# Attention over user histories: the first two layers in 64x32 instead of 64x64 tensor-engine tiles

### Which function is being tuned?

```python
B, S, D = (512, 200, 64); H1, H2 = (80, 40)
tgt = jnp.concatenate([target_emb per step, pos_emb], axis=-1) @ proj_w + proj_b
din = jnp.concatenate([tgt, seq, tgt - seq, tgt * seq], axis=-1)
h = sigmoid(din @ w1 + b1)             # 256 -> 80
h = sigmoid(h @ w2 + b2)               # 80 -> 40
score = jnp.where(mask == 0, -1e9, (h @ w3 + b3)[..., 0])
attn = jax.nn.softmax(score, axis=-1)
return jnp.einsum('bs,bsd->bd', attn, seq)
```

### What was edited?

In `layer1_first` and `layer2_first` each matmul is split in two along its output partitions. Each of the two takes 32 columns of the same weights, the same moving data, and writes 32 partitions of the same bank. Eight matmuls per `x` fill the array where four did; the matmul count of these two functions doubles (400 to 800 and 200 to 400). Nothing else differs.

```diff
 (layer1_first)
                     for k in range(2):
                         for i in range(2):
                             half = slice(i * D, (i + 1) * D)
-                            last = nc.tensor.matmul(pA[k * HALF:(k + 1) * HALF, i * 512:(i + 1) * 512], w[half, :],
-                                                    x(2 * u + k)[half, :], start=(x is x1), stop=(x is x2))
+                            for v in range(2):
+                                rows_of_it = slice(k * HALF + v * TILE, k * HALF + (v + 1) * TILE)
+                                last = nc.tensor.matmul(pA[rows_of_it, i * 512:(i + 1) * 512],
+                                                        w[half, v * TILE:(v + 1) * TILE], x(2 * u + k)[half, :],
+                                                        start=(x is x1), stop=(x is x2))
 (layer2_first)
                     for i in range(2):
                         for r in range(2):
                             half = slice(r * HALF, (r + 1) * HALF)
-                            nc.tensor.matmul(pL2[2 * k + r][i * HALF:(i + 1) * HALF, :], w2A[half, :],
-                                             HidA[u % NZA][half, i, :], start=True, stop=False)
+                            for v in range(2):
+                                units = slice(i * HALF + v * TILE, i * HALF + (v + 1) * TILE)
+                                nc.tensor.matmul(pL2[2 * k + r][units, :], w2A[half, v * TILE:(v + 1) * TILE],
+                                                 HidA[u % NZA][half, i, :], start=True, stop=False)
```

### What did one profiled run look like?

How to read it: one execution, slowest core, us unless ns; L and a number is a source line. 1 busy time by engine, 2 the same in 40 slices (tenths; PEclk the granted TensorE clock), 3 DMA queues, 4 the chain that set the end, 5 groups by cost and what they waited for, 6 DMA issues and landing times.

```text
span 272.6 us, 5786 instructions
## 1 busy us (share of the span) xinstructions
PE 263.0 (96%) x2230; PEld 88.6 (32%) x2230; DVE 224.7 (82%) x317; ACT 157.5 (58%) x267; POOL 204.1 (75%) x142
## 2 busy tenths in 40 slices
PE   7999799999999999999999999999999999999884
PEld 4673233232323322332323233223223323232252
DVE  2839999699699698896996996997979969956794
ACT  2413478556754774775576557648656855677611
POOL 8760000079899899899899898998998998989470
PEclk9999999999999999999999999999999999999999
DMA  6999999999999999799899999999989998960401
GB/s 108 176 197 153 176 161 222 261 145 310 185 173 305 180 161 329 125 167 331 136 149 338 150 182 317 167 256 240 160 265 217 156 333 136 367 268 0 154 2 22
DMA packets 212515, 53.71 MB, mean 197 GB/s; under 512 B 205144, under 2 KB 205704, under 8 KB 212488
## 3 DMA queue, kind: packets, MB, share of 16 engines
q1 hardware_dynamic: 208112, 52.31, 87.5%
q10 hardware_dynamic: 3800, 0.48, 1.1%
q0 software_dynamic: 576, 0.56, 1.0%
HBM read 53.20 MB, written 0.13 MB: 196 GB/s over the span
## 4 chain that ended last, share of the span: by engine, by line
PE 92%; DVE 4%; issue 2%; ACT 1%; POOL 0%; POOLq 0%; ACTq 0%
PE pA L454 33%; PE pB L464 16%; PE pL L480 15%; PE pL L487 10%; PE pB L501 7%; PE pA L383 3%; PE pL L508 2%; PE pL L529 1%; DVE X L685 1%; PE pT L394 1%; PE pL L423 1%; ACT G L325 1%; DVE mix_v L769 1%; DVE HidA L822 0%; PE pL L383 0%
## 5 line engine op out<-in xcount | busy, mean ns | idle before, releaser
L662 POOL TENSOR_TENSOR mix<-mix 128x520 f32<-128x520 f32 (+5 forms) x48 | 95.6, 1991 | 4.5
L316 ACT ACTIVATE HidA<-HidA,VA 128x512 f32<-128x512 f32 x100 | 67.0, 724 | 32.1 <-DVE HidA L822 32.1
L651 POOL TENSOR_TENSOR mix<-seq_sb,E 128x4096 f32<-128x4096 f32 (+2 forms) x12 | 76.2, 6349 | 4.9 <-ACT E L348 4.8
L325 ACT ACTIVATE G<-pL,bias 128x512 f32<-128x512 f32 x100 | 60.6, 688 | 28.8 <-PE pL L487 28.8
L692 DVE SCALAR_TENSOR_TENSOR X<-pT,P_pair,X 128x512 f32<-128x512 f32 x100 | 69.7, 739 | 0.2
L822 DVE TENSOR_TENSOR HidA<-pA,UA 128x1024 f32<-128x1024 f32 x50 | 59.9, 1198 | 7.7 <-PE pA L454 7.3
L685 DVE STREAM_TRANSPOSE X<-squares 128x1024 f32<-128x1024 f32 x50 | 61.8, 1235 | 1.6 <-DMA squares<-in_L_rec_sequence_emb 1.6
L454 PE MATMUL pA<-X,w_seq 64*64 64x512 f32 x400 | 53.8, 609 | 1.9 <-DVE HidA L822 1.8
L454 PE MATMUL pA<-X,w_sb 64*64 64x512 f32 x400 | 52.0, 589 | 0.0
L464 PE MATMUL pB<-X,wB 128*32 128x512 f32 x400 | 48.1, 598 | 0.0
L480 PE MATMUL pL<-HidA,w2A 64*64 64x512 f32 x400 | 47.5, 590 | 0.0
(11 more groups left out here) (130 smaller groups left out, 149.2 us busy)
## 6 DMA issues: line engine op xcount, KB each, us to landing
seq_sb<-in_L_rec_sequence_emb SPq DMA_DIRECT2D x12, 2048.0 KB, 9.9
squares<-in_L_rec_sequence_emb SPq DMA_DIRECT2D x92, 256.0 KB, 5.0
squares<-in_L_rec_sequence_emb SPq DMA_DIRECT2D x9, 128.0 KB, 3.9
seq_sb<-in_L_rec_sequence_emb SPq DMA_DIRECT2D x1, 1024.0 KB, 5.2
squares<-in_L_rec_sequence_emb POOLq DMA_DIRECT2D x4, 128.0 KB, 5.7
mask_i<-in_r_mask SPq DMA_DIRECT2D x1, 400.0 KB, 7.0
squares<-in_L_rec_sequence_emb ACTq DMA_DIRECT2D x3, 128.0 KB, 4.8
tgt_sb<-in_L_rec_target_emb SPq DMA_DIRECT2D x1, 128.0 KB, 2.3
```

Of the source, the lines that this page charges most:

```text
L316: last = nc.scalar.activation(h, h, ACT.Tanh, scale=0.5, bias=VA[:, 4 * u + i:4 * u + i + 1])
L325: nc.scalar.activation(G[p % NG][:, :], pL2[p % 4][:, :], ACT.Tanh, scale=0.5, bias=bias2[:, 0:1])\
L651: nc.gpsimd.tensor_tensor(mix[:, 0:k, 0:n, 0:D], seq_sb[c % RING][:, 0:k, 0:n, :], e[:, 0:k, 1:n + 1].unsqueeze(3).to_broadcast([P, k, n, ...
L662: nc.gpsimd.tensor_tensor(mix[:, 0:k, 0:n, :], mix[:, 0:k, 0:n, :], mix[:, 0:k, n:2 * n, :], ALU.add)\
```

### How fast was the old version?

| | |
|---|---|
| device time, median of 2 | 275.6 us |
| the profiled execution | 274.38 us, span 272.6 us |
| PE busy (matmul), instructions | 263.0 us (96%), 2230 |
| PEld busy (weight load), instructions | 88.6 us (32%), 2230 |
| DVE / ACT / POOL busy | 224.7 / 157.5 / 204.1 us |
| chain that ended last | PE 92%, DVE 4%, issue 2% |
| instruction fetch, queue q8 | 18 packets, 0.29 MB |
| granted TensorE clock | full in all 40 slices |
| DMA engines' mean busy share, 60 to 100 us | 1.01 |

### Faster or slower?

New time over old: 1.0153, so slower.

The changed kernel takes 281.2 us (median, 279.7 to 286.5), against 277.2 us for the kernel before in the same comparison: a ratio of 1.0153, 95% interval 1.0109 to 1.0197. It is 1.5 per cent slower, clear of noise and inside the 2 per cent band. The ratio is of the fast executions alone, as some executions fall into a slower state of the chip, and so it differs a little from the quotient of the two medians. The level of the kernel before differs between comparisons (277.2 us here, 273.9 to 274.0 in the later ones), so a time is set only against those of its own comparison.

What follows compares the result with a forecast made beforehand. TensorE was taken to set the pace (92% of the chain of waits): 0 for the groups, -0.6 us for the change of shape and +0.5 us for further tiles, total about 0, so 275.8 us, range 273.5 to 283.0.

Steps and rivals of the forecast that it cites:

- 2 per cent band: Whole kernel: chance 0.76 of a time within 2% of the kernel before, 0.05 faster, 0.19 slower.
- the forecast of no loss: Whole kernel: the terms sum to about 0, giving 275.8 us.
- The array keeps its pace: 50 groups of `pA` and 25 of `pL`: each keeps 1.72 us per sixteen old matmul records, so 0 change.
- Four streams of moving data: Groups of `pA` and `pL`: four moving streams must pass side by side, as the 128x32 group `pB` does already.
- twice the instructions: Groups of `pA` and `pL`: 32 matmul records and 32 loads issue in 1.72 us, 27 ns each.
- The change of shape gets 0.6 us cheaper: From `pB` into `pA`, 25 times: the first weight load shrinks from 133 to about 109 ns, -0.6 us.
- the further tiles cost 0.5 us: After the change of shape: four more tiles started one behind the other return about +0.5 us.
- The waits of VectorE and ScalarE on these groups stay: Waits of VectorE and ScalarE on the `pA` and `pL` groups: unchanged by the new tiles.
- The strongest way to slower is the instruction stream: Fetches beside full DMA engines: 2,400 more instructions, some 9 extra fetches each stalling PE 1.2 us, would give 286 us.

Runs made afterwards that it cites:

- the second 1,200: Eight instead of four already satisfied semaphore waits ahead of each matmul of the two functions, on the 64x64 kernel before the change: 399.3 us, ratio 1.4587.
- the first 1,200: Four already satisfied semaphore waits added ahead of each matmul of the two functions, on the 64x64 kernel before the change: 289.7 us, ratio 1.0556.

### Why was the prediction right, and where it was not?

The forecast was 275.8 us in a range of 273.5 to 283.0, no difference beyond 2 per cent. Measured were 281.2 us against 277.2, 1.5 per cent slower. The range and the 2 per cent band held, but the forecast of no loss did not: 0.1 per cent was forecast. The range was wide enough for a loss that the sum did not hold, and that part of the success is luck.

**The main cause of the 1.5 per cent is that the squares, the blocks of the sequence that VectorE transposes for layer 1, are loaded too late.** TensorE's instructions doubled in the two functions, so 27 instead of 18 blocks of 16 KB of instructions are fetched beside the loads of 53 MB that keep the DMA engines full (busy share 1.01 from 60 to 100 us in the kernel before). VectorE's waiting for squares rose from 1.6 to 6.2 us in the profile and TensorE's idle time ahead of layer 1 from 1.8 to 6.2 us; behind the longest gap, 3.6 us, the clock was granted at 0.57 for four microseconds, which cost 1.7 us more. Two experiments show it. With half of the users left out of the later loads for the weighted sum, so that the DMA engines have room, old and new tiles take the same times, 271 or 274 us. And with the old tiles and each matmul split into two of 256 columns, which adds the same number of instructions, the kernel was 1.15 per cent slower (0.7 to 1.6). The traces show the way: from 1.5 to 3 us behind the start of each block the 16 DMA engines were busy for 0.62 to 0.77 of the time, against 0.97 to 1.00 overall, in each of ten profiles.

Step by step:

- *The array keeps its pace.* Right: 1.72 us for a group of sixteen old or thirty-two new matmul records, and 1.88 us behind the 128x32 tiles, to the hundredth. Four streams of moving data and twice the instructions both pass. The Trainium skill, "TensorE: Matmul & The Clock Gate", section "Part 3: Packing small matmuls — row/col tiling", puts a further tile at about 4 ns; by it four more tiles add, as an estimate, some 16 ns to a round, and the rows show 1.72 us with four tiles and with eight.
- *The change of shape gets 0.6 us cheaper, the further tiles cost 0.5 us.* The load did fall from 133 to 107 ns, but neither term showed in a group's time. They cancelled or were never there, and no run tells which. The Trainium skill, "TensorEngine Tiling (Array Packing)", section "Key Properties", says that a change of tiling mode drains the engine; the 0.16 us between 1.72 and 1.88 us agree, and they don't follow the width of the tile.
- *The waits of VectorE and ScalarE on these groups stay; the total is about 0.* This is the step that failed. It counted TensorE's own terms and took the loads as given because TensorE was in all of the chain. But the squares of a group landed only 5.3 us before their use at group 8, 1.3 us at group 16 and 0.0 us at group 24 in the kernel before, so the lead was just used up at the end. Nor did the waits stay: VectorE's for squares rose from 1.6 to 6.2 us. With no lead left at the end, what slows the loads by a few microseconds can go into the time.
- *The strongest way to slower is the instruction stream, 0.29 to some 0.45 MB, each block stalling TensorE by 1.2 us, 286 us.* Right in its source (0.44 MB, nine more blocks) and wrong in its route. No stop of TensorE for instructions shows: its groups stand back to back at 1.72 us. The blocks hold up the data. With half of the users left out of the later loads for the weighted sum, five or six more blocks made the loads of 14 groups 5.4 to 8.0 us slower, 1.1 to 1.4 us per block, whose own packet takes 1.0 to 1.1 us on average. A sixteenth of that, its share if the engines evened it out, would have been invisible. The Trainium skill, "Runtime: NRT & Kernel Launch", section "Instruction fetch mechanics", says that instructions come in blocks of 16 KiB and that crossing a block's border is mostly hidden. The traces agree for the engine that executes them (2,400 more instructions, nine more packets of 16 KB, no stall); the loads beside it did pay.

Not settled: why a block costs the loads its full length. That all blocks of TensorE pass through one of the sixteen engines, on whose part each load then waits, fits the numbers and the idle time of the engines behind a block, but the profile doesn't name the engine. Open too is whether the tile shape adds to it. With room it could be 1.3 to 1.5 us. With all loads in place they took 215.3 and 216.3 us from group 2 to group 24 with the new tiles, and 210.2 us with the old tiles and halved columns, as before the change (210.1); how much of this is the shape, and how much the gap and the low clock of TensorE that follow late squares, no run separates. The intervals, 1.1 to 2.0 per cent for the change and 0.7 to 1.6 for the halves, overlap. Nor is it known what makes the two clusters at 271 and 274 us.

### What carries over to other kernels?

A chain that is nearly all TensorE doesn't mean that the loads have room. Read the lead of each load over its use along the kernel; if it shrinks, the loads set the next limit, and a change that leaves TensorE's time alone can still cost. The number of instructions is DMA traffic: doubling it in a hot loop for tiles that fill the array no better buys nothing and holds up loads. Of two ways to the same filling take the one with fewer and larger matmuls.

### What did the runs show of the hardware?

- Eight fp32 tiles of 64x32 run side by side at the rate of four of 64x64: 1.72 us for 32 records, 64 TensorE instructions at 27 ns each.
- An instruction block of 16 KB is one packet and took 1.0 to 1.1 us on average (0.9 to 1.5). Five or six more of them slowed 14 groups of loads by 5.4 to 8.0 us, and the 16 engines' mean busy share fell to 0.62 to 0.77 from 1.5 to 3 us behind a block's start.
- A satisfied wait that stands as an instruction of its own in TensorE's stream cost 91 ns in the second 1,200 (289.7 to 399.3 us), three to five times a matmul or a weight load at 20 to 27 ns; the first 1,200 added only 15.7 us (274.0 to 289.7).
- After TensorE had idled for 3.6 us the granted clock fell to the lower level for most of four microseconds, though the engine was busy again by then, and two groups took 2.86 and 2.58 us instead of 1.88 and 1.85. Shorter gaps went both ways: with the reduced loads the clock was 0.54 and 0.61 over 28 to 32 us behind an idle of 2.3 us (new tiles), and stayed full behind two of 2.3 us with the column halves.
